# Six product buffers and three GpSimd products per sixteen state-space steps

## The chip, the cores and the metric

One core of one Trainium2 chip runs the whole program in one launch. The metric is the device time of the launch in microseconds (us). The core has TensorE (PE in the profile), VectorE (DVE), ScalarE (ACT), GpSimd (POOL) and the sync engine (SP), each with its own instruction stream; semaphores order them. SBUF and PSUM are the on-chip memories.

## The reference, cut to what matters

A four-layer hybrid model of attention, feed-forward and recurrent blocks on 2048 columns of 128 features. The change lies in one block of layer 2, a selective state-space (Mamba) block with 256 inner channels and 16 states per channel:

```python
def _mamba(h, ...):                       # here 2 sequences of 1024 positions
    ...
    dA = jnp.exp(jnp.einsum('bld,dn->bldn', delta, A))
    dBu = jnp.einsum('bld,bln,bld->bldn', delta, Bm, u)
    def step(hst, inp):
        dA_t, dBu_t, C_t = inp
        hst = dA_t * hst + dBu_t
        y = jnp.einsum('bdn,bn->bd', hst, C_t)
        return (hst, y)
    ...
    y = ys.transpose(1, 0, 2) + u * D
    y = y * jax.nn.silu(z)
    return y @ out_proj_w
```

## The kernel before, in words

The program goes through a plan of 25 sections; each engine has one function per section. The section of this change is `L2m`, run once. Channels lie on the 128 partitions and the 1024 positions of a sequence along the free dimension. Two sequences (b) by two halves of the channels (d) by sixteen states (j) make 64 steps, `STEPS`, numbered k = 0 to 63 (line 2369); j is k modulo 16. One step is one recurrence of 128 channels over 1024 positions, and all engines work on it in turn:

- **TensorE, `l2m_pe`, loop at line 2409.** Turn k of the loop issues, in this order: the C row of step k, spread over the partitions into PSUM (`PC_`, line 2415, "C(k)"); the addition of the product of step k-2 into the sum `MY` in PSUM by a multiplication with the identity (line 2425, "y(k-2)"); and the B row of step k+3 (line 2439, "b(k+3)"). C and b appear in the profile under the helper's line 512. Both need one two-matmul group; y is a float32 group of four matmul rows in the profile. Each waits: C(k) until `PC_` has been read by step k-1, y(k-2) for the finished product of step k-2, b(k+3) for the scan of step k, whose PSUM tile it takes.
- **ScalarE, `l2m_act`, line 2501.** In turn k it copies the B row of step k+3 from PSUM to SBUF (`BS`, line 2512; line 519 in the profile) and then writes the decay exp(A·delta) of step k+2 into the PSUM tile just freed (`DA`, line 2520). For a step whose C product is GpSimd's it first copies the C row to SBUF (`MCP`, line 2507).
- **GpSimd, `l2m_pool`, line 2611.** For each k it forms the input product delta·u·B (line 2616, "input product", `DB[k % 4]`). It waits for the copied B row of step k and for y(k-4), which is the last reader of that buffer. After input product k it forms the C product of step k-2, state times C row, if that step is GpSimd's (line 2620). At j = 7 it also forms delta·u of the next block (`du`, line 2608).
- **VectorE, `l2m_dve`, line 2572.** For each k it runs the scan over 1024 positions (line 2582), which needs the decay and the input product of step k, and then the C product in place of the input product (line 2588), unless the step is GpSimd's. A block of sixteen steps ends with one addition of u·D to the finished sum (`y_added`, line 2570; line 516 in the profile). It stands between the scan and the C product of the next block's step j = 1.

`by_pool(k)` (line 2371) names GpSimd's steps: j = 1, 5, 9, 13, four of sixteen. GpSimd's states and C rows have one buffer each (`MHP`, `MCP`), so the next of GpSimd's scans and C copies wait for its C product of four steps before. `DB` (line 2363) has four buffers of 128 by 1024 float32. `VXT` (line 465) is an SBUF tile of 2048 columns that only section `L1f` uses, which is over by then. No DMA is issued inside the loop. After the loop the last `y_added` is followed by gating, the output projection and a second product (lines 2590 to 2598), one after the other.

Of the kernel before, what the change touches and what calls it, by code (L numbers as in the profile page):

```python
# [448 lines left out]
def program(nc, plan, wall, half, pad, xin, out):  # L449
    where, _ = places(plan)  # L450
    ctx = ExitStack()
    with ctx:
# [1907 lines left out]
            return SOFT[b][:, 1024 * d:1024 * d + 1024]  # L2360

        DA = [PS[:, 2048:3072], PS[:, 0:1024]]
        DB = [TP[:, 2048:3072], TP[:, 3072:4096], AR[:, 23552:24576], AR[:, 24576:25600]]
        HS = [big(4)[:, 0:1024], big(4)[:, 1024:2048]]
        MHP, MCP = TP[:, 0:1024], TP[:, 1024:2048]
        BS = [big(1)[:, 0:1024], big(1)[:, 1024:2048]]
# [2 lines left out]
        STEPS = [(b, d, j) for b in range(2) for d in range(2) for j in range(16)]  # L2369

        def by_pool(k):
            return k % 4 == 1

        def l2m_pe(e, w, s, W):
            n, h, y = big(0), big(1), big(1)
# [33 lines left out]
            for k in range(-3, len(STEPS) + 2):  # L2409
                if 0 <= k < len(STEPS):  # L2410
                    b, d, j = STEPS[k]
                    w.wait_ge(*free[2])
                    w.wait_ge(*free[3])
                    for o in range(2):
                        t = mm(e, PC_[:, cs(o)], (H["J32"][:, 16 + j:17 + j].to_broadcast([96, 128]), BC[0:96, 1024 * b + 512 * o:1024 * b + 512 * o + 512]))
                    t.then_inc(*F.ssm_c.up((s, k)))
                    free[2] = free[3] = (F.ssm_c_copied if by_pool(k) else F.ssm_hc).on((s, k))
                if k >= 2:
                    b, d, j = STEPS[k - 2]
                    w.wait_ge(*F.ssm_hc.on((s, k - 2)))  # L2420
                    if j == 0:
                        w.wait_ge(*free[6])
                        w.wait_ge(*free[7])
                    for o in range(2):
                        t = e.matmul(MY[:, cs(o)], C("I"), DB[(k - 2) % 4][:, cs(o)], start=(j == 0), stop=(j == 15))  # L2425
                    t.then_inc(*F.ssm_y.up((s, k - 2)))
                    if j == 15:
                        free[6] = free[7] = F.ssm_y_added.on((s, b, d))
                if k + 3 < len(STEPS):
                    b, d, j = STEPS[k + 3]  # L2430
                    if k >= 0:
                        w.wait_ge(*F.ssm_scan.on((s, k)))
                    elif k == -1:
                        w.wait_ge(*F.ssm_b_copied.on((s, 0)))
                    else:
                        for p in ((0, 1), (4, 5))[k + 3]:
                            w.wait_ge(*free[p])
                    for o in range(2):
                        t = mm(e, PB_[(k + 3) % 2][:, cs(o)], (H["J32"][:, j:j + 1].to_broadcast([96, 128]), BC[0:96, 1024 * b + 512 * o:1024 * b + 512 * o + 512]))
                    t.then_inc(*F.ssm_b.up((s, k + 3)))  # L2440
# [14 lines left out]
        def l2m_act(e, w, s, W):  # L2455
            h, y = big(1), big(1)
            e.activation(MA, W("al"), ACT.Exp, bias=0.0, scale=1.0).then_inc(*F.ssm_a.up(s))
            for n_, (c, d) in enumerate(IN):
                p = bank(n_ % 8)
                w.wait_ge(*F.ssm_in.on((s, c, d)))  # L2460
                if d < 2:
                    copy(e, UP[:, d, c // 2, 3 + 512 * (c % 2):515 + 512 * (c % 2)], p)
                    e.activation(MU[:, d, cs(c)], p, ACT.Identity, bias=W("conv_b")[:, d:d + 1], scale=W("cw")[:, 4 * d + 3:4 * d + 4]).then_inc(*F.ssm_tap.up((s, c, d)))
                else:
                    e.activation(MZ[:, d - 2, cs(c)], p, ACT.Silu).then_inc(*F.ssm_z.up((s, c, d)))

            def middle(c):
                rest, q1 = LOW[c]
                w.wait_ge(*F.ssm_bc_rest.on((s, c)))
                copy(e, q1, rest).then_inc(*F.ssm_q1.up((s, c)))  # L2470
                w.wait_ge(*F.ssm_q1.on((s, c)))
                copy(e, BC[32:64, cs(c)], q1).then_inc(*F.ssm_bc_mid.up((s, c)))

            for b in range(2):
                both = (2 * b, 2 * b + 1)
                for d in range(2):
                    o = MU[:, d, 1024 * b:1024 * b + 1024]
                    w.wait_ge(*F.ssm_conv.on((s, d, b)))
                    e.activation(o, o, ACT.Silu).then_inc(*F.ssm_silu.up((s, d, b)))
                for c in both:  # L2480
                    w.wait_ge(*F.ssm_dt.on((s, c)))
                    copy(e, DTB[:, cs(c)], bank(4 * (c % 2))[0:8, :]).then_inc(*F.ssm_dt_copied.up((s, c)))
                for c in both:
                    w.wait_ge(*F.ssm_bc.on((s, c)))
                    copy(e, BC[0:32, cs(c)], bank(4 * (c % 2) + 1)[0:32, :]).then_inc(*F.ssm_bc_high.up((s, c)))
                for c in both:
                    for d in range(2):
                        w.wait_ge(*F.ssm_delta.on((s, c, d)))
                        e.activation(soft(c, d), bank(4 * (c % 2) + 2 + d), ACT.Abs, bias=W("dt_b")[:, d:d + 1]).then_inc(*F.ssm_abs.up((s, c, d)))
                for c in both:  # L2490
                    middle(c)
            for b in range(2):
                for d in range(2):
                    w.wait_ge(*F.ssm_abs.on((s, 2 * b + 1, d)))
                    e.activation(soft_half(b, d), soft_half(b, d), ACT.Exp, scale=-1.0).then_inc(*F.ssm_small.up((s, b, d)))
            for b in range(2):
                for d in range(2):
                    w.wait_ge(*F.ssm_small.on((s, b, d)))
                    e.activation(soft_half(b, d), soft_half(b, d), ACT.Ln, bias=1.0).then_inc(*F.ssm_log.up((s, b, d)))
            w.wait_ge(*F.ssm_a_negated.on(s))  # L2500
            for k in range(-3, len(STEPS)):
                if k >= 0 and by_pool(k):
                    w.wait_ge(*F.ssm_c.on((s, k)))
                    if k >= 4:
                        w.wait_ge(*F.ssm_hc.on((s, k - 4)))
                    w.wait_ge(*F.ssm_softplus.on((s, 0, 1)))
                    copy(e, MCP, PC_).then_inc(*F.ssm_c_copied.up((s, k)))
                if k + 3 < len(STEPS):
                    if k >= -1:
                        w.wait_ge(*F.ssm_bu.on((s, k + 1)))  # L2510
                    w.wait_ge(*F.ssm_b.on((s, k + 3)))
                    copy(e, BS[(k + 3) % 2], PB_[(k + 3) % 2]).then_inc(*F.ssm_b_copied.up((s, k + 3)))
                if -2 <= k < len(STEPS) - 2:
                    b, d, j = STEPS[k + 2]
                    if j == 0:
                        w.wait_ge(*F.ssm_softplus.on((s, b, d)))
                    if k >= 0:
                        w.wait_ge(*F.ssm_scan.on((s, k)))
                    w.wait_ge(*F.ssm_b_copied.on((s, min(k + 3, len(STEPS) - 1))))
                    e.activation(DA[k % 2], MD[:, d, 1024 * b:1024 * b + 1024], ACT.Exp,  # L2520
                                 scale=MA[:, 16 * d + j:16 * d + j + 1]).then_inc(*F.ssm_da.up((s, k + 2)))
            for c in ALL:
                w.wait_ge(*F.ssm_out.on((s, c)))
                copy(e, y[:, cs(c)], bank(c)).then_inc(*F.ssm_out_copied.up((s, c)))

        def l2m_dve(e, w, s, W):
# [43 lines left out]
                stt(e, MU[:, d, t_], MU[:, d, t_], W("D")[:, d:d + 1], MY, ALU.mult, ALU.add).then_inc(*F.ssm_y_added.up((s, b, d)))  # L2570

            for k, (b, d, j) in enumerate(STEPS):
                db, hs = DB[k % 4], MHP if by_pool(k) else HS[k % 2]
                if k == 0:
                    w.wait_ge(*F.ssm_softplus.on((s, 1, 1)))
                w.wait_ge(*F.ssm_da.on((s, k)))
                w.wait_ge(*F.ssm_bu.on((s, k)))
                if by_pool(k) and k >= 4:
                    w.wait_ge(*F.ssm_hc.on((s, k - 4)))
                if not by_pool(k) and k >= 2 and not by_pool(k - 2):  # L2580
                    w.wait_ge(*F.ssm_hc.on((s, k - 2)))
                e.tensor_tensor_scan(hs, DA[k % 2], db, 0.0, ALU.mult, ALU.add).then_inc(*F.ssm_scan.up((s, k)))  # L2582
# [17 lines left out]
        def l2m_pool(e, w, s, W):  # L2600
# [10 lines left out]
            for k, (b, d, j) in enumerate(STEPS):  # L2611
                w.wait_ge(*F.ssm_du.on((s, b, d)))
                w.wait_ge(*F.ssm_b_copied.on((s, k)))
                if k >= 4:
                    w.wait_ge(*F.ssm_y.on((s, k - 4)))
                e.tensor_tensor(DB[k % 4], DU[:, d, 1024 * b:1024 * b + 1024], BS[k % 2], ALU.mult).then_inc(*F.ssm_bu.up((s, k)))
                if k >= 2 and by_pool(k - 2):
                    w.wait_ge(*F.ssm_scan.on((s, k - 2)))
                    w.wait_ge(*F.ssm_c_copied.on((s, k - 2)))
                    e.tensor_tensor(DB[(k - 2) % 4], MHP, MCP, ALU.mult).then_inc(*F.ssm_hc.up((s, k - 2)))  # L2620
                if j == 7 and (b, d) != (1, 1):
                    du(*((b, 1) if d == 0 else (1, 0)))
            for c in ALL:
                w.wait_ge(*F.ssm_y_added.on((s, c // 2, 1)))
# [498 lines left out]
```

## Time and profile before

| what | value |
|---|---|
| median of 3 runs | 4387.26 us (4381.35 to 4872.67) |
| the profiled execution, its own time | 4381.53 us |
| its span, first to last instruction | 4379.8 us |
| TensorE clock granted over the span | 0.918 of full speed |
| scans of the loop, first to last start | 2364.88 to 2588.55 us |
| VectorE, busy share of the span | 68% |
| GpSimd, busy share of the span | 29% |
| TensorE, busy share of the span | 88% |

The shares are averages over 25 sections with different limits; the loop is about 5% of the span. In the rows below a time is us from the start of the span, then the length in us; `[x <-E]` says that the engine sat idle for x us before and that engine E ended it. `xN` means that N instructions are merged into the row.

### The profile page before, as it was taken

How to read it: one execution, taken by the hardware profiler on the slowest of the kernel's cores; microseconds unless marked ns; L12 is line 12 of the kernel's file. 1: busy time of each engine (PE TensorE's matmuls, PEld its weight loads, DVE VectorE, ACT ScalarE, POOL GpSimd, SP SyncE). 2: the span in 40 equal slices, each digit the busy share in tenths (PEclk: the TensorE clock that was granted, in tenths of full speed). 3: DMA queues.
4: the chain of work that ended last, by engine and by line, in shares of the span. 5: the costliest groups of instructions: out<-in, count | busy, mean ns of one | idle time of the engine just before them, and what ended most of it. 6: DMA issues, size and time to landing. Idle time of an engine off the chain costs nothing.

```text
span 4379.8 us, 63073 instructions
## 1 busy us (share of the span) xinstructions
PE 3866.0 (88%) x22574; PEld 1863.3 (43%) x22576; DVE 2956.8 (68%) x7834; ACT 2377.7 (54%) x4077; POOL 1260.1 (29%) x1851
## 2 busy tenths in 40 slices
PE   8899968999889988998886888999998999969999
PEld 5222335555422235555552235555554334433343
DVE  4899665777589967777446984666667863378732
ACT  3477743566447765666446654454543773327732
POOL 1100022333220013333023872111114323433334
PEclk8799978899979998999987998999997999979999
DMA  1100002222020012221000000000001100011000
GB/s 56 25 20 16 15 35 77 58 57 58 18 64 19 16 48 64 57 56 44 6 11 0 0 9 9 9 18 9 18 32 27 29 11 0 32 25 25 15 0 10
DMA packets 57937, 120.47 MB, mean 28 GB/s; under 512 B 17140, under 2 KB 17140, under 8 KB 56344
## 3 DMA queue, kind: packets, MB, share of 16 engines
q1 hardware_dynamic: 56472, 114.87, 9.9%
q8 instruction: 179, 2.93, 0.3%
q10 hardware_dynamic: 1152, 1.57, 0.2%
q14 instruction: 134, 1.10, 0.1%
HBM read 40.88 MB, written 1.05 MB: 10 GB/s over the span
## 4 chain that ended last, share of the span: by engine, by line
PE 54%; DVE 26%; ACT 6%; POOL 5%; issue 5%; SPq 2%; DMA 1%; ACTq 0%; POOLq 0%; DVEq 0%
PE PS L512 31%; DVE SM L1275 7%; PE PS L1185 7%; PE PS L1137 5%; PE PS L2782 3%; DVE AR L516 2%; PE PS L1167 2%; PE PS L539 1%; SPq L2090 1%; POOL SV L609 1%; DVE AR L2582 1%; DVE AR L597 1%; DVE AR L1986 1%; PE PS L2425 1%; DVE TP L1272 1%
## 5 line engine op out<-in xcount | busy, mean ns | idle before, releaser
L512 PE MATMUL PS<-AR,WS 128*128 128x512 f32 (+1 forms) x2112 | 1050.2, 636 | 75.2 <-DVE AR L516 28.7
L1237 ACT ACTIVATE AR<-PS 128x1024 f32<-128x1024 f32 (+3 forms) x896 | 788.8, 931 | 205.3 <-PE PS L1167 201.2
L1275 DVE TENSOR_REDUCE SM<-PS 128x1 f32<-128x512 f32 x1280 | 803.1, 683 | 72.9 <-PE PS L1137 71.6
L519 ACT ACTIVATE AR<-PS 128x512 f32<-128x512 f32 (+6 forms) x568 | 358.4, 635 | 512.1 <-PE PS L512 422.1
L512 PEld LDWEIGHTS PS<-AR,WS 128*128 128x128 f32 (+1 forms) x2112 | 399.1, 200 | 528.1 <-issue 400.1
L1137 PE MATMUL PS<-AR 51*128 51x512 bf16 (+3 forms) x1792 | 508.2, 383 | 62.6 <-DVE SM L1275 15.9
L1185 PE MATMUL PS<-AR 128*32 128x512 f32 (+3 forms) x3584 | 447.2, 571 | 2.5 <-POOL AR L1327 1.9
L1928 ACT ACTIVATE AR<-AR,SM 128x128 f32<-128x128 f32 x512 | 248.0, 486 | 265.1 <-DVE SM L516 262.3
L1137 PEld LDWEIGHTS PS<-AR 51*128 51x128 bf16 x1792 | 133.2, 94 | 598.5 <-DVE SM L1275 404.4
L1167 PE MATMUL PS<-AR 51*128 51x512 bf16 (+3 forms) x1792 | 288.7, 366 | 8.3 <-ACT AR L1237 5.3
L512 PE MATMUL PS<-AR,H 115*115 115x128 bf16 (+3 forms) x912 | 219.1, 314 | 72.8 <-POOL MBT L1319 14.4
L2059 POOL TENSOR_TENSOR AR<-AR,SM 128x256 f32<-128x256 f32 x256 | 162.7, 636 | 380.7 <-DVE SM L1994 362.2
L1313 POOL CAST MBT<-SM 128x8 bf16<-128x8 f32 x128 | 28.2, 220 | 832.0 <-DVE SM L1278 691.2
L607 POOL TENSOR_SCALAR SV<-LNS 128x4 f32<-128x4 f32 x148 | 28.8, 194 | 816.9 <-DVE LNS L590 560.1
L2856 DVE TENSOR_TENSOR AR<-AR,PS 128x512 f32<-128x512 f32 x128 | 87.4, 687 | 255.2 <-PE PS L512 255.2
L1272 DVE CUSTOM_DVE_ANT_0 TP<-PS,H 128x384 f32<-128x384 f32 (+3 forms) x512 | 226.1, 486 | 41.0 <-PE PS L1137 35.7
L516 DVE SCALAR_TENSOR_TENSOR AR<-PS,WS,AR 128x512 f32<-128x512 f32 x148 | 109.7, 747 | 186.5 <-PE PS L512 159.1
L2870 POOL TENSOR_TENSOR AR<-AR 128x512 f32<-128x512 f32 x128 | 159.4, 1268 | 230.0 <-ACT AR L519 230.0
L512 PE MATMUL PS<-AR 128*128 128x16 f32 (+3 forms) x920 | 196.0, 363 | 27.9 <-DVE AR L914 10.9
L2066 POOL TENSOR_TENSOR AR<-AR,TP 128x512 f32<-128x512 f32 x128 | 162.2, 1267 | 183.5 <-DVE TP L516 183.5
L512 PE MATMUL PS<-WS,AR 128*128 128x256 f32 (+4 forms) x640 | 194.5, 445 | 18.8 <-DVE TP L516 9.2
L512 PEld LDWEIGHTS PS<-AR,H 115*115 115x115 bf16 (+3 forms) x912 | 97.3, 121 | 243.1 <-POOL MBT L1319 48.0
(321 smaller groups left out, 6888.4 us busy)
## 6 DMA issues: line engine op xcount, KB each, us to landing
TP<-RAW SPq DMA_DIRECT2D x512, 64.0 KB, 2.0
AR<-AR SPq DMA_DIRECT2D x720, 32.0 KB
VXT<-AR SPq DMA_DIRECT2D x120, 128.0 KB, 2.4
WS<-wall SPq DMA_DIRECT2D x4, 3654.5 KB, 11.2
WS<-wall SPq DMA_DIRECT2D x8, 902.5 KB, 4.4
WS<-wall SPq DMA_DIRECT2D x2, 3334.5 KB, 10.8
WS<-wall SPq DMA_DIRECT2D x1, 2384.0 KB, 9.1
WS<-wall SPq DMA_DIRECT2D x1, 1543.5 KB, 6.1
```

What stands on the lines that cost most here:

```text
L512: t = e.matmul(o, l, r, start=(n == 0), stop=(n == len(pairs) - 1))
L516: return e.scalar_tensor_tensor(out=o, in0=a, scalar=s, in1=b, op0=f1, op1=f2)
L519: return e.activation(o, i, ACT.Copy, scale=1.0)
L1137: e.matmul(bank(p, m), l, r, start=True, stop=True).then_inc(*F.at_scores_max.up((s, k, i, rr, k0, g)))
L1167: t = e.matmul(sv[:, g, off:512], l, r, start=True, stop=True)
L1185: t = e.matmul(bank(7)[32 * j:32 * j + 32, t0:t1], V[:, 8 * b + kti, v0:v0 + 32], pv[:, j % 2, t0:t1], start=(kti == 0), stop=(kti == nk - 1))
L1237: e.activation(pv[:, :, off:512], sv[:, :, off:512], ACT.Exp, scale=scale).then_inc(*F.at_exp.up((s, u, p2)))
L1272: e.tensor_tensor_reduce(out=slot(5 + len(masked) % 3, m), in0=bank(ring(n + g), m), in1=H["MASKED"][:, 512 - m:512], scale=1.0, scalar=-3 ...
L1275: e.tensor_reduce(top, bank(ring(n + g), m), AX.X, ALU.max).then_inc(*F.at_max.up((s, k, i, rr, k0, g)))
L1928: t = e.activation(pw[:, z, :], pw[:, z, :], ACT.Exp, bias=nm[:, 2 + z:3 + z], scale=rq[:, z:z + 1], accum_out=nm[:, 4 + z:5 + z])
L2059: e.tensor_tensor(pw, pw, nm[:, 4:6].unsqueeze(2).to_broadcast([128, 2, 128]), ALU.mult).then_inc(*F.win_p.up((s, u - 1)))
L2066: e.tensor_tensor(d, d, slot(4 + j % 4), ALU.add).then_inc(*F.head_sum.up((s, g, j)))
```

## The change

The ring `DB` grows from four buffers to six; the two new ones lie in `VXT`. All index and wait arithmetic of the ring goes from 4 to 6. GpSimd takes the C product at j = 2, 6 and 13 in place of 1, 5, 9 and 13; the waits for its single state and C row buffers name the step of GpSimd that came before. `du` moves from j = 7 to j = 10.

```diff
-        DB = [TP[:, 2048:3072], TP[:, 3072:4096], AR[:, 23552:24576], AR[:, 24576:25600]]
+        DB = [TP[:, 2048:3072], TP[:, 3072:4096], AR[:, 23552:24576], AR[:, 24576:25600], VXT[:, 0:1024], VXT[:, 1024:2048]]
...
         def by_pool(k):
-            return k % 4 == 1
+            return k % 16 in (2, 6, 13)
+
+        def pooled_ahead(k):
+            return max(m for m in range(-3, k) if by_pool(m))
...
-                        t = e.matmul(MY[:, cs(o)], C("I"), DB[(k - 2) % 4][:, cs(o)], start=(j == 0), stop=(j == 15))
+                        t = e.matmul(MY[:, cs(o)], C("I"), DB[(k - 2) % 6][:, cs(o)], start=(j == 0), stop=(j == 15))
...
-                    if k >= 4:
-                        w.wait_ge(*F.ssm_hc.on((s, k - 4)))
+                    if k >= 3:
+                        w.wait_ge(*F.ssm_hc.on((s, pooled_ahead(k))))
...
-                db, hs = DB[k % 4], MHP if by_pool(k) else HS[k % 2]
+                db, hs = DB[k % 6], MHP if by_pool(k) else HS[k % 2]
...
-                if by_pool(k) and k >= 4:
-                    w.wait_ge(*F.ssm_hc.on((s, k - 4)))
+                if by_pool(k) and k >= 3:
+                    w.wait_ge(*F.ssm_hc.on((s, pooled_ahead(k))))
...
-                if k >= 4:
-                    w.wait_ge(*F.ssm_y.on((s, k - 4)))
-                e.tensor_tensor(DB[k % 4], DU[:, d, 1024 * b:1024 * b + 1024], BS[k % 2], ALU.mult).then_inc(*F.ssm_bu.up((s, k)))
+                if k >= 6:
+                    w.wait_ge(*F.ssm_y.on((s, k - 6)))
+                e.tensor_tensor(DB[k % 6], DU[:, d, 1024 * b:1024 * b + 1024], BS[k % 2], ALU.mult).then_inc(*F.ssm_bu.up((s, k)))
...
-                    e.tensor_tensor(DB[(k - 2) % 4], MHP, MCP, ALU.mult).then_inc(*F.ssm_hc.up((s, k - 2)))
-                if j == 7 and (b, d) != (1, 1):
+                    e.tensor_tensor(DB[(k - 2) % 6], MHP, MCP, ALU.mult).then_inc(*F.ssm_hc.up((s, k - 2)))
+                if j == 10 and (b, d) != (1, 1):
```

## Rows read from the trace of the kernel before

**Rows 1.** Window of one round: length, busy us of PE, PEld, DVE, ACT, POOL; clock

```profile
2481.13:2539.09 57.96, 47.89 (x130) 17.42 (x128) 51.42 (x30) 38.04 (x36) 48.89 (x22) 0.94 0.00 1
```

**Rows 2.** Waits of VectorE in the loop: total us, times, longest us

```profile
DVE AR L2582 <- POOL TP L2616: 12.5, 11, 2.8
DVE AR L2588 <- PE PS L512: 6.7, 4, 1.9
DVE AR L516 <- PE PS L2425: 4.3, 4, 3.6
DVE AR L2582 <- ACT PS L2520: 1.3, 4, 0.6
```

**Rows 3.** Timeline of VectorE: start us, length us, instruction

```profile
2364.88 2.29 DVE L2582 TENSOR_TENSOR_SCAN AR<-PS,TP 128x1024 f32<-128x1024 f32 x1
...
2379.26 2.29 DVE L2582 TENSOR_TENSOR_SCAN AR<-PS,TP 128x1024 f32<-128x1024 f32 x1 [0.57 <-ACT PS L2520]
...
2484.59 2.28 DVE L2582 TENSOR_TENSOR_SCAN TP<-PS,TP 128x1024 f32<-128x1024 f32 x1
2487.09 1.28 DVE L516 SCALAR_TENSOR_TENSOR AR<-AR,WS,PS 128x1024 f32<-128x1024 f32 x1 [0.22 <-PE PS L2425]
2488.29 2.28 DVE L2582 TENSOR_TENSOR_SCAN AR<-PS,AR 128x1024 f32<-128x1024 f32 x1
...
2495.20 2.28 DVE L2582 TENSOR_TENSOR_SCAN AR<-PS,TP 128x1024 f32<-128x1024 f32 x1
2497.51 1.22 DVE L2588 TENSOR_TENSOR TP<-AR,PS 128x1024 f32<-128x1024 f32 x1
2498.65 2.28 DVE L2582 TENSOR_TENSOR_SCAN TP<-PS,TP 128x1024 f32<-128x1024 f32 x1
2500.85 2.26 DVE L2582 TENSOR_TENSOR_SCAN AR<-PS,AR 128x1024 f32<-128x1024 f32 x1
...
2510.65 2.29 DVE L2582 TENSOR_TENSOR_SCAN AR<-PS,TP 128x1024 f32<-128x1024 f32 x1 [2.82 <-POOL TP L2616]
...
2520.47 1.22 DVE L2588 TENSOR_TENSOR AR<-AR,PS 128x1024 f32<-128x1024 f32 x1 [1.90 <-PE PS L512]
...
2525.93 2.29 DVE L2582 TENSOR_TENSOR_SCAN AR<-PS,TP 128x1024 f32<-128x1024 f32 x1 [0.47 <-POOL TP L2616]
...
2590.87 1.22 DVE L2588 TENSOR_TENSOR AR<-AR,PS 128x1024 f32<-128x1024 f32 x1
2595.69 1.28 DVE L516 SCALAR_TENSOR_TENSOR AR<-AR,WS,PS 128x1024 f32<-128x1024 f32 x1 [3.60 <-PE PS L2425]
```

**Rows 4.** Timeline of GpSimd around one long wait of VectorE

```profile
2497.81 2.36 POOL L2616 TENSOR_TENSOR AR<-AR 128x1024 f32<-128x1024 f32 x1 [1.10 <-PE PS L2425]
2501.26 2.35 POOL L2616 TENSOR_TENSOR AR<-AR 128x1024 f32<-128x1024 f32 x1 [1.10 <-PE PS L2425]
2503.58 2.35 POOL L2620 TENSOR_TENSOR TP<-TP 128x1024 f32<-128x1024 f32 x1
2505.89 2.35 POOL L2608 TENSOR_TENSOR AR<-AR 128x1024 f32<-128x1024 f32 x1
2508.21 4.63 POOL L2616 TENSOR_TENSOR TP<-AR 128x1024 f32<-128x1024 f32 x2
```

**Rows 5.** Timeline of TensorE: y, b, the wait before a slow stretch, the last y

```profile
2495.78 1.88 PE L2425 MATMUL PS<-AR,CS 128*128 128x512 f32 x4
2497.54 0.60 PE L512 MATMUL PS<-AR,H 96*128 96x512 bf16 x2
...
2513.00 0.70 PE L512 MATMUL PS<-AR,H 96*128 96x512 bf16 x2 [2.45 <-DVE AR L2582]
...
2592.06 3.60 PE L2425 MATMUL PS<-AR,CS 128*128 128x512 f32 x8
```

**Rows 6.** Timeline of ScalarE: the copy of one B row (step 22)

```profile
2494.78 1.02 ACT L519 ACTIVATE AR<-PS 128x1024 f32<-128x1024 f32 x1 [1.22 <-PE PS L512]
```

**Rows 7.** Granted TensorE clock (first figure after the busy times) after that wait

```profile
2512.00:2516.00 4.00, 2.45 (x6) 0.99 (x7) 3.97 (x3) 2.93 (x4) 3.16 (x2) 0.67 0.00 0
2516.00:2520.00 4.00, 4.00 (x8) 1.44 (x7) 2.57 (x2) 1.32 (x3) 1.15 (x1) 0.50 0.00 0
```

## The prediction

> **What bounds the kernel now.** I read the page first, then one round of the loop by engine, the waits of VectorE, and the timelines of one round. Of 57.96 us of a round VectorE is busy 51.42, GpSimd 48.89, TensorE 47.89, ScalarE 38.04 [rows 1]. The reader is to see that no engine is full and that VectorE, the fullest, idles 6.5 us a round. Its waits say why: 12.5 us of scans waiting for GpSimd's input product, 6.7 us of C products waiting for TensorE, 1.3 us for ScalarE, and at block ends 4.3 us for the sum, 3.6 of it behind the last step [rows 2].
>
> Where nothing is late VectorE sets the pace. A step whose C product is its own takes 2495.20 to 2498.65, 3.46 us (3.45 in this pair); a step of GpSimd's takes 2498.65 to 2500.85, 2.20 us [rows 3]. The waits come from GpSimd's release. Input product 22 starts at 2497.81 because it waited for y(18); the B row of step 22 had been copied by 2494.78 + 1.02 = 2495.80 [rows 4, 6]. The buffer held it back for 2.0 us, not the data.
>
> I call **lead** the time by which an input product starts before it must. It must start 2.44 us before its scan (2508.21 to 2510.65) [rows 3, 4]. Input product 22 has 2500.85 - 2.44 - 2497.81 = 0.60 us of lead. Instructions of GpSimd follow each other at 2.31 us (2503.58, 2505.89, 2508.21) [rows 4]. At j = 7 three stand in a row, input product 23, C product 21 and du: 6.93 us against a step of 3.46. So 0.6 + 3.46 - 6.93 = -2.9, and the scan of step 24 waits 2.82 [rows 3]. With C product but no du it is 0.6 + 3.46 - 4.62 = -0.56, and step 28 waits 0.47 [rows 3]. TensorE is the third link: it sat 2.45 us behind the long wait [rows 5], after which its granted clock went from full to half, 0.67 and then 0.50 in two stretches of 4 us [rows 7], and the C row of step 26 came 1.90 us late [rows 3]. The rounds k = 16 to 31 and 32 to 47 each show this pattern, the first one too; the last has no du and no such clock fall.
>
> **The change part by part.**
>
> *Six buffers.* Input product k waits for y(k-6), which is two steps older. The next limit is the copied B row. Scan 19 started one own step before scan 20, at 2495.20 - 3.46 = 2491.74; the B row of step 22 was there at 2495.80, 4.06 us later, and a hand-over takes some 0.1 (2.44 less the 2.35 of an input product), so 4.16 us [rows 3, 4, 6]. So the lead can be at most D - 2.44 - 4.16 = D - 6.6, where D is the time from scan k-3 to scan k: 3.78 us with three steps of VectorE's own (10.38), 2.52 with one of GpSimd's among them (9.12).
>
> *Placing 2, 6, 13 and du at 10.* Each step changes the lead by VectorE's step less what GpSimd issues in it: +1.15 (3.46 - 2.31) ordinarily, -0.11 at a step of GpSimd's (2.20 - 2.31), -1.16 (3.46 - 4.62) two steps after one (j = 4, 8, 15) and at j = 10; always capped as above. Started at j = 13 with 3.65: j = 14: 2.52; 15: 2.52; 0: 1.36; 1: 2.51; 5: 2.5; 6: 3.7; 7 and 8: 2.52; 9: 1.36; 10: 2.51; 11: 1.35; 12: 2.50; 13: 3.65 again (2, 3 and 4 lie above 3.6). It never goes below 1.35, so no scan waits for GpSimd. The 12.5 us go, and with them the wait that put TensorE to half clock. What is late next is nothing in GpSimd; VectorE's own work sets the pace.
>
> *One C product goes back to VectorE.* A round has 13 own steps and 3 of GpSimd's: +1.26 us (3.46 - 2.20). GpSimd loses one of 21 instructions a round. In-order neighbours: TensorE reaches y(k) of a GpSimd step in turn k+2, some 0.6 us after the scan of k+2 starts; with the lead at j = 15, 2.52, GpSimd's C product is then done 0.3 us before that scan, so b and C behind y are not held up. At j = 4 and 8 it is the same or earlier. The single `MHP` and `MCP` are free at least four steps before they are wanted, as before.
>
> *y_added.* It stood behind a GpSimd scan (j = 1) and now stands behind an own scan and ahead of its C product. 2484.59 to 2487.09 to 2488.29 [rows 3]: 2.50 + 1.20 = 3.70, that is 1.50 more than 2.20. Now 2.50 + 1.20 + 1.14 (product to next scan, 2497.51 to 2498.65) = 4.84, 1.38 more than 3.46. It happens in three rounds. What is queued behind it on VectorE is C product 17, and for that waits C(18) on TensorE: a gap of some 2.0 us there (b ends about 2.9 us, C(18) starts 4.98 us after scan 17 starts), three times. I cost it at 0.5 us in all: if the clock falls to half in it, y(16) and C(19) are late, bounded by 0 (clock stays, or slack takes it) and by 1.90 + 0.47 = 2.4 us each [rows 3]; TensorE is behind only by what the low stretch takes, GpSimd no longer waits for y, so I take a value near the lower end.
>
> *Two waits' new form, the new place of two buffers.* No cost: the waits name steps long done, and a scan that reads `AR` or `TP` takes 2.26 to 2.29 us alike [rows 3]; another SBUF tile costs between -0.03 and +0.03 us a scan, 0 taken.
>
> *The sum.* The first four steps stay: scans 0 to 4 from 2364.88 to 2379.26 hold the start at half clock, and three own steps and one of GpSimd's stand there before and after [rows 3]. From step 4: ten own and two of GpSimd's, 10 × 3.46 + 2 × 2.20 = 39.0, to step 16 at 2418.26. Three rounds of 12 × 3.46 + 4.84 + 3 × 2.20 = 52.96 (before: 57.96) end at 2577.14. Before, that point was 2590.87 + 1.14 = 2592.01 [rows 3]: 14.9 us less. Tail: before, y(62) began at 2592.06 and took 3.60 with y(63), since y(61) ahead of it had to wait for GpSimd's last C product; the last y_added started 4.82 us after the last C product did [rows 3, 5]. After, y(61) is done 2.34 us and y(62) 4.10 us into the last step, y(63) 1.88 later at 5.98, while the last product starts at 2.32: 3.70 with the semaphore, 1.1 less. In all 14.9 + 1.1 - 0.5 = 15.5 us. Against the profiled execution, 4381.53 us, that is 4366 us. That execution lies at the lower of the runs shown and 5.7 us under their median, 4387.26, so the range reaches further up than down.
>
> **A rule of the Trainium skill.** Behind the one long gap of 2.45 us the granted clock halved [rows 5, 7]. TensorE: Matmul & The Clock Gate (HAM oscillation — how this bites in real kernels) says that a matmul stream which keeps stopping for others pays the fall and the recovery again each time. The rows agree for the du gap; by the rule the 2.0 us gap behind y_added would do the same, which is the first rival.
>
> **The rivals.**
> 1. *The clock falls behind every y_added and costs in full.* For: a gap of 2.0 us is near 2.45, and that one fell in all of three rounds. Against: TensorE works up to 2.9 us into that step, and the clock was 1.00 over most of the loop with waits of 0.65 each step. Three times 2.4 us in place of the 0.5: 4366 + 6.7 = 4373 us.
> 2. *The buffers don't lengthen the lead.* Something behind y(k-4), the copied B row on ScalarE, holds the input product as long, and the lead stays 0.6. Then four places (j = 5, 9, 11, 0) wait 0.56 us: 2.2 us a round, four rounds, 9 us: 4375 us. Against: B row 22 was there 2.0 us before its product [rows 4, 6].
> 3. *Slower: only VectorE's work changes.* The waits a round, 2.82 + 1.90 + 0.47 and some 0.75 more at step 26 and the round's end, are kept by the in-order queues of TensorE, and VectorE gets 1.26 us more a round: 4 × 1.26 = 5 us, 4387 us. It decides where less than 1.3 of the some 6 us go. Against: the lead arithmetic gives both waits of before within 0.1 us. Of the Trainium skill, Perfetto Trace Analysis (Identifying the Most-Contended Engine) would have the engine with the highest occupancy relieved first; that is VectorE here, and the change loads it, so by the page it would be this rival's 4387.
>
> That the change does nothing would need y(k-4) not to be what input products wait for, and the 1.10 us that products 22 and 23 wait for the line of y would have to be read wrongly [rows 4].
>
> **How the numbers follow.** Forecast 0.79, first rival 0.09, second 0.07, third 0.03, something else (another clock history in the other 24 sections) 0.02. The forecast's own range is 4360 (no cost behind y_added; the start without the 1.8 us that its 14.38 hold over 3 × 3.46 + 2.20; some 3 us of a kinder clock behind the loop) to 4372 (4366 and the 5.7 us between profiled execution and median). With the first two rivals' times, and the same spread above, the range is 4357 to 4384. A measurement can tell about 2%, 88 us; VectorE's whole idle time in the loop is some 25 us [rows 2], so faster by over 2% has 0.01, within 2% 0.98, slower by over 2% 0.01.
>
> **What would show it.** Right: rounds of 53.0 us between scans 16, 32 and 48; no wait of L2582 for GpSimd over 0.1 us after the first steps; GpSimd's waits for L2425 gone, in their place waits for ScalarE's B row; clock 1.00 through the former du stretch; the last y_added 3.7 us after the last C product starts. Wrong: scans at j = 5, 9, 11 or 0 waiting for GpSimd (second rival), C products at j = 3 or 4 waiting for TensorE at a clock of 0.50 (first), a round of 58 us or more (third).

## The result and the profile after

| | before | after |
|---|---|---|
| median of the runs made together | 4384.53 us | 4366.14 us |
| profiled execution, its own time | 4381.53 us | 4366.17 us |
| span | 4379.8 us | 4364.4 us |

The ratio after to before is 0.9958, with a 95% interval from 0.9945 to 0.9972. That is faster by 18 us (12 to 24), far inside the 2% that were called no change and clear of zero. 4366 us had been forecast. One run of the kernel before took 4872.67 us and is left out of the ratio as a slow run.

I split each span at the first scan of the loop (step 0) and at the last addition of u·D: what runs ahead of the loop, the loop, and what runs behind it.

| | ahead | loop | behind |
|---|---|---|---|
| before | 2364.9 | 230.8 | 1784.1 |
| after | 2367.4 | 216.8 | 1780.2 |

The loop gave 14.0 us. The other 1.4 us of the spans' difference of 15.4 come from code that is the same in both kernels: 2.5 us later into the loop and 3.9 us less behind it.

The two full rounds after, k = 16 to 31 and k = 32 to 47, answer to [rows 1]; the columns are the window, its length, busy us of PE, PEld, DVE, ACT and POOL, and the granted clock:

```profile
2420.82:2474.71 53.89, 45.74 (x128) 16.83 (x128) 52.29 (x31) 37.17 (x36) 46.63 (x21) 0.97 0.00 0
2474.71:2527.55 52.84, 44.33 (x128) 16.15 (x128) 52.21 (x32) 37.18 (x36) 46.55 (x21) 1.00 0.00 1
```

A round took 57.96 us and takes 52.84, or 53.89 where the clock fell for a time. VectorE's busy time rose by 0.8 us, and its idle time fell from 6.5 to 0.6 us in the second of the two. It is now the bound: 52.2 of 52.8 us.

VectorE's waits in the loop, the list that answers to [rows 2]:

```profile
DVE AR L516 <- PE PS L2428: 3.1, 4, 2.4
DVE AR L2591 <- PE PS L512: 1.9, 2, 1.2
DVE AR L2585 <- ACT PS L2523: 1.5, 3, 0.6
DVE TP L2591 <- PE PS L512: 0.7, 1, 0.7
```

The 12.5 us of scans waiting for GpSimd are gone to the last one. What is left is the start (1.2 and 0.6 us), the end (2.4), 0.22 us ahead of each earlier addition of u·D, and two places where a C product waits for TensorE and the next scan for ScalarE.

VectorE's timeline, to be read beside [rows 3]: the first steps, one block end with the wait behind it, the starts of rounds, and the last step.

```profile
2367.37 2.29 DVE L2585 TENSOR_TENSOR_SCAN AR<-PS,TP 128x1024 f32<-128x1024 f32 x1
...
2381.90 2.29 DVE L2585 TENSOR_TENSOR_SCAN AR<-PS,VXT 128x1024 f32<-128x1024 f32 x1 [0.60 <-ACT PS L2523]
...
2424.28 2.28 DVE L2585 TENSOR_TENSOR_SCAN AR<-PS,VXT 128x1024 f32<-128x1024 f32 x1
2426.78 1.28 DVE L516 SCALAR_TENSOR_TENSOR AR<-AR,WS,PS 128x1024 f32<-128x1024 f32 x1 [0.22 <-PE PS L2428]
2427.98 1.22 DVE L2591 TENSOR_TENSOR VXT<-AR,PS 128x1024 f32<-128x1024 f32 x1
2429.11 2.28 DVE L2585 TENSOR_TENSOR_SCAN TP<-PS,TP 128x1024 f32<-128x1024 f32 x1
2431.31 2.27 DVE L2585 TENSOR_TENSOR_SCAN AR<-PS,TP 128x1024 f32<-128x1024 f32 x1
2434.24 1.22 DVE L2591 TENSOR_TENSOR TP<-AR,PS 128x1024 f32<-128x1024 f32 x1 [0.66 <-PE PS L512]
2435.80 2.29 DVE L2585 TENSOR_TENSOR_SCAN AR<-PS,AR 128x1024 f32<-128x1024 f32 x1 [0.34 <-ACT PS L2523]
...
2580.57 1.22 DVE L2591 TENSOR_TENSOR AR<-AR,PS 128x1024 f32<-128x1024 f32 x1
2584.18 1.28 DVE L516 SCALAR_TENSOR_TENSOR AR<-AR,WS,PS 128x1024 f32<-128x1024 f32 x1 [2.40 <-PE PS L2428]
```

The step with the block end takes 2429.11 - 2424.28 = 4.83 us. Scans that read the new tile `VXT` take the same 2.28 to 2.29 us. Behind the block end C product 19 comes 0.66 us late.

GpSimd around du (line 2611), which answers to [rows 4], and one ordinary input product later in the round; below them the scan of the step whose input product starts at 2454.95:

```profile
2450.34 2.36 POOL L2619 TENSOR_TENSOR AR<-AR 128x1024 f32<-128x1024 f32 x1
2452.65 2.36 POOL L2611 TENSOR_TENSOR AR<-AR 128x1024 f32<-128x1024 f32 x1
2454.95 2.36 POOL L2619 TENSOR_TENSOR AR<-AR 128x1024 f32<-128x1024 f32 x1
2457.27 4.68 POOL L2619 TENSOR_TENSOR VXT<-AR 128x1024 f32<-128x1024 f32 x2
...
2466.31 2.35 POOL L2619 TENSOR_TENSOR TP<-AR 128x1024 f32<-128x1024 f32 x1 [1.11 <-ACT AR L519]
```

```profile
2458.71 2.28 DVE L2585 TENSOR_TENSOR_SCAN AR<-PS,AR 128x1024 f32<-128x1024 f32 x1
```

GpSimd passes du without a pause and without making a scan wait, and where an input product does wait it now waits for ScalarE's copy of the B row (but for one wait of 0.2 us), no longer for y. The lead behind du, at j = 11, is 2458.71 - 2454.95 - 2.44 = 1.32 us, where 1.35 had been worked out. Read in the same way, the leads of this round at j = 0, 8, 9 and 13 are 1.33, 2.51, 1.34 and 3.60 us, for 1.36, 2.52, 1.36 and 3.65.

TensorE behind the block end, with the same columns as [rows 5], and the granted clock in windows of 4 us:

```profile
2426.62 0.61 PE L512 MATMUL PS<-AR,H 96*128 96x512 bf16 x2
2429.25 0.61 PE L512 MATMUL PS<-AR,H 96*128 96x512 bf16 x2 [2.03 <-DVE VXT L2591]
2429.69 2.89 PE L2428 MATMUL PS<-VXT,CS 128*128 128x512 f32 x4
```

```profile
2424.00:2428.00 4.00, 2.81 (x8) 0.99 (x8) 3.78 (x4) 2.69 (x3) 2.39 (x2) 1.00 0.00 0
2428.00:2432.00 4.00, 2.75 (x6) 1.16 (x7) 4.00 (x4) 2.49 (x3) 2.88 (x2) 0.80 0.00 0
2432.00:2436.00 4.00, 4.00 (x11) 1.59 (x10) 3.00 (x3) 2.14 (x2) 3.18 (x2) 0.77 0.00 0
```

C(18) stands behind C product 17, and that behind the addition of u·D: TensorE sits 2.03 us, the clock falls, and y(16) takes 2.89 us instead of 1.88. In the long wait of before [rows 7] the clock was low for longer.

### The profile page after: what moved, and what is told of

Its sections match the earlier page's. It is cut to its first block, busy times and chain, and to the rows that moved or that the text cites. A ratio compares the mean times of both kernels' runs of the same rounds, so it can differ in the third digit from the quotient of the medians.

```text
span 4364.4 us, 63064 instructions
## 1 busy us (share of the span) xinstructions
PE 3847.7 (88%) x22574; PEld 1859.5 (43%) x22576; DVE 2960.0 (68%) x7838; ACT 2373.8 (54%) x4073; POOL 1249.4 (29%) x1847
## 3 DMA queue, kind: packets, MB, share of 16 engines
HBM read 40.88 MB, written 1.05 MB: 10 GB/s over the span
## 4 chain that ended last, share of the span: by engine, by line
PE 55%; DVE 27%; ACT 6%; issue 5%; POOL 4%; SPq 1%; DMA 1%; ACTq 0%; POOLq 0%; DVEq 0%
PE PS L512 32%; DVE SM L1275 7%; PE PS L1185 7%; PE PS L1137 5%; PE PS L2785 3%; DVE AR L2585 2%; DVE AR L516 2%; PE PS L1167 2%; PE PS L539 1%; POOL SV L609 1%; DVE AR L597 1%; PE PS L1897 1%; DVE AR L1986 1%; DVE TP L1272 1%; SPq L2090 1%
## 5 line engine op out<-in xcount | busy, mean ns | idle before, releaser
L512 PE MATMUL PS<-AR 128*128 128x16 f32 (+3 forms) x920 | 193.4, 360 | 27.9 <-DVE AR L914 10.9
## 6 DMA issues: line engine op xcount, KB each, us to landing
WS<-wall SPq DMA_DIRECT2D x4, 3654.5 KB, 11.1
```

Of the source, the lines that this page charges most:

```text
L512: t = e.matmul(o, l, r, start=(n == 0), stop=(n == len(pairs) - 1))
```

## The experiments

All times of loops and rounds are from the profiled execution of the run; "loop" is as above. Ratios are to the kernel before on the same chip, with 95% intervals.

**Which part makes the gain: six buffers alone.** The edit is to the changed kernel.

```diff
-            return k % 16 in (2, 6, 13)
+            return k % 16 in (1, 5, 9, 13)
...
-                if j == 10 and (b, d) != (1, 1):
+                if j == 7 and (b, d) != (1, 1):
```

> Six buffers alone: GpSimd keeps j = 1, 5, 9, 13 and du stays at j = 7. Lead theory (an input product is held by the last reader of its buffer; six buffers raise the lead's cap from 0.6 to 2.5 us): the three instructions in a row at j = 7 now cost 2.5 + 3.46 - 6.93 = -0.95, so the scan at j = 8 waits about 1.0 us in place of 2.8, the waits of 0.5 us at j = 0, 4, 12 go, no long gap on TensorE, clock 1.00. A round is 12 x 3.46 + 3 x 2.20 + 3.70 + 0.95 = 52.8 us, and from the first scan to the last addition of u*D 213 us, against 230.8 before and 216.8 after: this part alone does better than the whole change. Rival (the new places make the gain, buffers don't lengthen the lead): rounds of 58 us, 231 us.

Measured: rounds of 52.72 and 52.72 us, loop 212.7 us, ratio 0.9936 (0.9918 to 0.9955). VectorE at the du step of the second round:

```profile
2444.88 2.29 DVE L2585 TENSOR_TENSOR_SCAN AR<-PS,TP 128x1024 f32<-128x1024 f32 x1 [0.92 <-POOL TP L2619]
```

The wait at j = 8 is 0.92 us, where 0.95 had been worked out, and there is no other wait for GpSimd in the round. The buffers lengthen the lead by what the arithmetic says, and this part alone shortens the loop by 18.1 us, more than the whole change (14.0).

**The places alone, on four buffers.** The edit takes `VXT` out of `DB` and sets 6 back to 4 in the changed kernel.

```diff
-        DB = [TP[:, 2048:3072], TP[:, 3072:4096], AR[:, 23552:24576], AR[:, 24576:25600], VXT[:, 0:1024], VXT[:, 1024:2048]]
+        DB = [TP[:, 2048:3072], TP[:, 3072:4096], AR[:, 23552:24576], AR[:, 24576:25600]]
...
-                if k >= 6:
-                    w.wait_ge(*F.ssm_y.on((s, k - 6)))
+                if k >= 4:
+                    w.wait_ge(*F.ssm_y.on((s, k - 4)))
```

> The new places (j = 2, 6, 13, du at 10) with four buffers. Lead theory: cap 0.6 us behind each step of GpSimd's, so the scans at j = 0, 5 and 9 wait 0.55 us each; a round is 52.96 + 1.7 + 0.3 = 54.9 us, with up to 1.3 more where the clock falls behind the addition of u*D; 222 to 227 us from the first scan to the last such addition. Rival (places alone make the gain): no wait for GpSimd, rounds of 53 to 54 us, 217 us as after.

Measured: rounds of 54.69 and 54.72 us, loop 222.6 us, ratio 0.9974 (0.9960 to 0.9987). The waits of VectorE for GpSimd in the loop, and two of them:

```profile
DVE AR L2585 <- POOL TP L2619: 5.8, 11, 0.6
```

```profile
2445.69 2.29 DVE L2585 TENSOR_TENSOR_SCAN AR<-PS,TP 128x1024 f32<-128x1024 f32 x1 [0.50 <-POOL TP L2619]
...
2458.85 2.29 DVE L2585 TENSOR_TENSOR_SCAN AR<-PS,TP 128x1024 f32<-128x1024 f32 x1 [0.53 <-POOL TP L2619]
```

All eleven waits are at j = 5, 9 and 0, of 0.50 to 0.60 us, as the lead of 0.6 us gives them. The gain of 8.2 us is less than half of what the buffers bring alone.

The addition of u·D stands here as in the changed kernel, and TensorE has the same gap behind it in all three blocks; the first, and the granted clock from behind the start to the end of the loop:

```profile
2436.15 0.61 PE L512 MATMUL PS<-AR,H 96*128 96x512 bf16 x2 [2.03 <-DVE TP L2591]
```

```profile
2388.00:2594.00 206.00, 169.24 (x479) 62.25 (x480) 195.22 (x112) 134.98 (x128) 173.17 (x76) 1.00 0.00 1
```

The clock did not fall behind any of the three, and behind them no C product waits for TensorE and no scan for ScalarE.

**du alone moved, on four buffers and the old places** (j = 7 to j = 10 in the kernel before).

> The kernel before with du alone moved, j = 7 to j = 10; four buffers, GpSimd at 1, 5, 9, 13. Lead theory: lead stays at 0.6, so the extra instruction still costs a wait where it stands: scans at j = 8, 11, 12 and 0 wait 0.5, 0.5, 1.2 and 0.5 us; rounds of 55.0 us, 222 us from the first scan to the last addition of u*D. If the long row of three was all that mattered (it and the clock fall behind it, 2.82 + 1.90 + 0.22 + 0.47 us a round): rounds of 52.6 us, 214 us. If du costs the same wherever it stands: 58 us, 231 us.

Measured: rounds of 54.81 and 54.45 us, loop 221.2 us, ratio 0.9968 (0.9958 to 0.9979). In the second round:

```profile
2461.08 2.29 DVE L2585 TENSOR_TENSOR_SCAN AR<-PS,AR 128x1024 f32<-128x1024 f32 x1 [0.24 <-POOL AR L2619]
...
2465.69 2.29 DVE L2585 TENSOR_TENSOR_SCAN AR<-PS,TP 128x1024 f32<-128x1024 f32 x1 [1.07 <-POOL TP L2619]
...
2469.63 2.29 DVE L2585 TENSOR_TENSOR_SCAN TP<-PS,TP 128x1024 f32<-128x1024 f32 x1 [0.39 <-ACT PS L2523]
```

The lead theory's round is 0.2 to 0.5 us too long; the waits at j = 8 (0.53) and 12 (1.07) are where it puts them, that at 11 is 0.24 instead of 0.5, and at 0 there is none in two of three rounds, while ScalarE's decay is late at 13 and 14. In just these two rounds the granted clock fell behind a gap of 1.84 us on TensorE, while it waited for GpSimd's C product 25 (0.57 in a window of 4 us); in the third round the same gap stands and the clock stayed. The second round and the third:

```profile
2463.34 3.50 PE L2428 MATMUL PS<-TP,CS 128*128 128x512 f32 x4 [1.84 <-POOL TP L2623]
...
2518.16 1.98 PE L2428 MATMUL PS<-TP,CS 128*128 128x512 f32 x4 [1.84 <-POOL TP L2623]
```

```profile
2463.00:2467.00 4.00, 3.66 (x6) 1.52 (x7) 2.90 (x3) 0.24 (x1) 2.61 (x3) 0.57 0.00 0
2518.00:2522.00 4.00, 3.84 (x11) 1.83 (x12) 2.89 (x3) 1.30 (x3) 4.00 (x3) 1.00 0.00 0
```

Neither "the long row was all" (52.6) nor "du costs the same anywhere" (58) holds. Taking the three instructions in a row apart, without a buffer, is worth 9.6 us.

**The mis-sized term: the addition of u·D behind the C product of j = 1.**

```diff
-                if j == 1 and k > 1:
-                    y_added(k - 2)
                 if not by_pool(k):
                     ...
                     e.tensor_tensor(db, hs, PC_, ALU.mult).then_inc(*F.ssm_hc.up((s, k)))
+                if j == 1 and k > 1:
+                    y_added(k - 2)
```

> The changed kernel, with the addition of u*D one place later on VectorE, behind the C product of j = 1 instead of ahead of it. Theory: the waits of 0.66 and 0.34 us after scan 19 and of 0.67 and 0.60 us after scan 51 come from a TensorE gap of 2 us behind that addition; here C(18) no longer waits behind it, the gap is 0.7 us, the clock stays 1.00 from step 4 on, all rounds are 52.8 us and the loop is 214.0 us against 216.8. Rival (these waits come from the start of a block, du or the ring of six): they stay, rounds of 52.7 to 54.0 us, 216.3 us.

Measured: rounds of 52.64 and 52.66 us, loop 213.9 us, ratio 0.9944 (0.9925 to 0.9963). TensorE behind the same block end:

```profile
2421.34 0.61 PE L512 MATMUL PS<-AR,H 96*128 96x512 bf16 x2 [0.65 <-DVE VXT L2589]
2422.53 1.98 PE L2428 MATMUL PS<-VXT,CS 128*128 128x512 f32 x4 [0.58 <-DVE AR L516]
```

The one gap of 2.03 us has become two of 0.65 and 0.58, y(16) takes 1.98 us, and behind step 4 no wait is left but the last. Of the 2.9 us, some 0.6 come from the order itself (52.84 - 52.65, three times); 2.3 are the waits behind the fallen clock.

**More work for GpSimd, with the lead in view.** Six buffers; the first keeps four C products at j = 1, 5, 9, 13 with du at j = 4, the second gives it five at j = 1, 4, 7, 10, 13 with du at j = 3.

> Six buffers, GpSimd keeps its four C products at j = 1, 5, 9, 13, du at j = 4, where the lead is largest. Lead theory: leads of 2.9 at j = 4, 1.7 at 5, 1.6 at 6, 2.5 at 7, 1.4 at 8 and never below 1.3, so no scan waits for GpSimd; VectorE's own work is 12 x 3.46 + 3 x 2.20 + 3.70 = 51.8 us a round; 209.8 us from the first scan to the last addition of u*D, 7.0 us less than after. Rival (three products of sixteen are the most that GpSimd can take without holding up the scans): waits for GpSimd at j = 8 and 12, rounds of 52.7 us as with six buffers alone, 212.7 us.

> Six buffers, five C products on GpSimd at j = 1, 4, 7, 10, 13, du at j = 3. VectorE's own work would be 11 x 3.46 + 4 x 2.20 + 3.70 = 50.6 us a round, GpSimd's 22 instructions at 2.31 are 50.8 us. Lead theory: the lead drains by 0.2 to 0.3 us a round and stays just above or at zero from j = 4 on, waits of at most 0.3 us, rounds of 50.9 us, 206 us for the loop. Rival (GpSimd near full brings the old waits back through TensorE, which stands in order behind its C products): rounds of 52 to 53 us, 211 us or more, and TensorE at half clock at times.

Measured with four: rounds of 51.71 and 51.70 us, loop 209.6 us, no wait for GpSimd; ratio 0.9969 (0.9957 to 0.9981). With five: rounds of 50.72 and 50.91 us, loop 205.7 us, ratio 0.9933 (0.9919 to 0.9947). Both rivals fall. With five GpSimd has no idle time left, a round of the run with five buffers below:

```profile
2412.92:2463.66 50.74, 45.34 (x128) 16.05 (x128) 50.06 (x30) 38.71 (x38) 50.74 (x23) 1.00 0.00 0
```

VectorE is busy 50.06 and GpSimd 50.74 of 50.74 us: the two are nearly level, with GpSimd the fuller. A sixth product would make it the bound by the same count (23 instructions at 2.31 us are 53.1 us); that was not run.

**Is the sixth buffer needed?** Five buffers in place of six, once in the kernel with the addition behind the C product, once with five products on GpSimd.

```diff
-        DB = [..., VXT[:, 0:1024], VXT[:, 1024:2048]]
+        DB = [..., VXT[:, 0:1024]]
...
-                if k >= 6:
-                    w.wait_ge(*F.ssm_y.on((s, k - 6)))
+                if k >= 5:
+                    w.wait_ge(*F.ssm_y.on((s, k - 5)))
```

> The changed kernel with the addition of u*D behind the C product of j = 1 (as the run before it of that form) and five buffers in place of six. Lead theory: y(k-5) ends 2.6 us after scan k-3 starts, the copied B row is there after 4.16 us, so the fifth buffer already takes the buffer out of the way and the sixth does nothing: rounds of 52.7 us, 213.9 us, the same within 0.3 us. Rival (each buffer adds to the lead): waits for GpSimd come back, rounds of 53.5 us or more.

> Five buffers and five C products on GpSimd (j = 1, 4, 7, 10, 13, du at j = 3). Lead theory: the fifth buffer is enough, y(k-5) ends at most 3.1 us after scan k-3 starts where the copied B row takes 4.16: rounds of 50.7 to 50.9 us, loop 205.7 us as with six. Rival (with GpSimd full the sixth buffer is needed): waits for GpSimd at scans two steps behind its own, rounds of 51.5 us or more. Against the kernel before, 25 us of the loop.

Measured: rounds of 52.65 and 52.64 us and a loop of 213.95 us, against 213.94 with six; with five products rounds of 50.74 and 50.89 us and a loop of 205.71 us against 205.74, ratio 0.9931 (0.9911 to 0.9952). The sixth buffer does nothing for the loop in either. The first of the two was run only once, so its whole time, 4375.34 us, says nothing.

**du in one of GpSimd's own steps.** Four products, six buffers, du at j = 5.

> Six buffers, four C products on GpSimd at j = 1, 5, 9, 13, du at j = 5 in place of 4. Lead theory: 3.8 at j = 5 falls to 1.4 at 6, 2.5 at 7, 1.4 at 8: no wait, rounds of 51.7 us, loop 209.6 us as with du at 4. Rival (du in a step of GpSimd's own, which takes VectorE 2.20 us only, holds up the next scan): a wait at j = 6, rounds of 52.5 us or more.

Measured: rounds of 51.70 and 51.69 us, loop 209.9 us. Only in the first round, where the lead is still building up, does a scan wait:

```profile
2388.50 2.29 DVE L2585 TENSOR_TENSOR_SCAN AR<-PS,TP 128x1024 f32<-128x1024 f32 x1 [0.17 <-POOL TP L2619]
```

**Does the kernel follow its loop?** The changed kernel again, on one chip with the two runs last named.

> The changed kernel once more, on one chip with the two that follow, to see how far whole times follow the loop. Theory (a gain in the loop is a gain of the kernel, the rest scatters with TensorE's granted clock in other sections): loop 213.9 to 217.5 us, as the clock falls behind none to three of the additions of u*D; the two others 4 to 11 us below it in the loop and, within some 6 us of scatter, in whole time. Rival (what the loop gains is lost again behind it): whole times of all three within 3 us.

| run | ahead | loop | behind | median | ratio to before |
|---|---|---|---|---|---|
| changed kernel again | 2364.7 | 216.8 | 1777.5 | 4361.1 | 0.9959 (0.9944 to 0.9973) |
| four products, du at 5 | 2368.2 | 209.9 | 1781.1 | 4360.9 | 0.9957 (0.9940 to 0.9974) |
| five products, five buffers | 2358.3 | 205.7 | 1775.1 | 4350.2 | 0.9931 (0.9911 to 0.9952) |

Five products follow: 11.1 us in the loop, 10.9 in the median. Four products do not: 6.9 us less in the loop and 0.2 in the median; the four-product run with du at 4 did no better (0.9969). In the profiled executions the difference lies in the parts ahead and behind, 3.5 and 3.6 us, whose code is the same. Single executions scatter by more than 7 us in those parts (below). Chance alone is still a poor answer, since the medians show it twice: median less loop is 4151.0 us with du at 5 against 4144.3 for the changed kernel, over seven and eight runs, and on another chip 4156.4 with du at 4 against 4147.7 for the kernel before, over six and twelve. So for four products the rival (what the loop gains is lost again outside it) stands, and its cause wasn't found. The fastest versions found are the two with five products, level with each other in the loop and in the ratio (0.9931 and 0.9933) and ahead of both kernels; five buffers do for them.

## Why the prediction was right, and where it was not

- **GpSimd's release as the cause of the waits: right, and shown.** The lead arithmetic gives the waits of the changed kernel (none), its leads to within 0.1 us at the places read above, and, as closely, the waits of the buffers alone (0.92 for 0.95) and of the places alone (0.50 to 0.60 for 0.55). With du alone moved it misses at two places, 0.24 for 0.5 at j = 11 and, in the two rounds in which the clock fell, none for 0.5 at j = 0. The prediction's step numbers 18 to 28 are sixteen too low: its rows lie in the round k = 32 to 47, which starts at 2481.13 [rows 1]. The arithmetic goes by j alone, so nothing hangs on that.
- **VectorE's own work as the next bound: right.** A round of 52.96 us was worked out, 52.84 came where the clock held. Steps 4 to 16 took 38.92 us for 39.0.
- **The start kept: right within 0.15 us** (14.53 for 14.38).
- **The tail: right.** The last addition starts 3.61 us after the last C product for 3.70; 1.2 us gained for 1.1.
- **The addition of u·D behind its block: the gap and the fall of the clock came, the size was wrong.** The prediction said of the gap of some 2.0 us on TensorE "I cost it at 0.5 us in all". The gap is 2.03 us; the clock fell behind two of three, at 1.05 us (53.89 - 52.84) and about 1.3 us (the waits of 0.67 and 0.60 at steps 51 and 52), 2.3 us in all. That is about a third of the 7 us of the first rival. With the addition moved the gap is gone, and the fall and the waits with it. The gap alone is not enough, though: with the places on four buffers the same three gaps of 2.03 us stand and the clock never falls. So how many falls come could not be told from the rows, and why it was two of three stays open.
- **The sum: 15.5 us forecast for the loop, 14.0 measured.** The fall of the clock took 1.8 us more than its 0.5; rounds 0.12 us shorter than worked out gave some 0.4 back. That the profiled execution is 15.4 us shorter all the same is luck: 1.4 us came from code outside the loop.
- **The rivals.** The first happened in part: two falls instead of three, at about half of the 2.4 us each. The second, a limit behind the buffers that keeps the lead at 0.6, is refuted by six buffers alone. The third, more work with the same waits, is refuted by the rounds.
- **What the prediction did not ask** is which part pays. Its own arithmetic holds the answer: four products and six buffers give 51.8 us a round of VectorE's work against 53.0 with three. The C product given back to VectorE is a loss in the loop, bought for a lead that a better place for du gives without it.

The Trainium skill, Perfetto Trace Analysis (Identifying the Most-Contended Engine), says of the engine with the highest occupancy: "Optimize this engine first." The third rival read that as taking work off it, and this reading failed here: the change loaded VectorE by 0.8 us a round and still took 5.1 us off the round, since the round had 6.5 us of waiting in it. Once the waits were gone, taking work off VectorE paid in the loop (rounds of 51.7 us with four products on GpSimd, 50.7 with five).

## What to carry to other kernels

Where a slower helper feeds the engine that sets the pace, work out the helper's lead step by step: add what a step of the pacing engine takes, subtract what the helper issues in it, and cap the sum by what releases the helper. That gives the number of buffers (up to the next limit, here five), the place for extra work (where the lead is largest) and the helper's share (until both engines are level). Test the parts of a change alone: here one part alone shortened the loop by more than all of them together. And compare the whole time as well: four products gained 7 us on the changed kernel in the loop and nothing in the whole.

## What the runs showed of the hardware

In the changed kernel TensorE has a gap of 2.02 to 2.03 us behind each block end. The granted clock fell behind the first and the third and not behind the second, and so it did in a second execution, with the same waits of 0.66, 0.34, 0.67 and 0.60 us. With the places alone on four buffers three gaps of 2.03 us stand in the same places and the clock fell behind none; with du alone moved it fell behind two of three gaps of 1.84 us, and in the kernel before behind all three of 2.45 us. In the runs with no gap over 0.9 us behind the first three steps of the loop, six buffers alone and the addition behind the C product among them, it never fell before the last addition. Equal gaps with nearly equal work around them can thus end either way; what decides it isn't shown.

The parts outside the loop scatter more than this change is worth. The loop's start lay between 2358.3 and 2375.7 us in twelve profiled executions whose code up to there is the same. The scatter begins early; TensorE's granted clock (first figure after the busy times) from 36 to 51 us, in the kernel before and then in the one with six buffers alone:

```profile
36.00:51.00 15.00, 13.59 (x53) 9.76 (x54) 7.44 (x29) 4.08 (x9) 0.00 (x0) 0.59 0.00 1
```

```profile
36.00:51.00 15.00, 13.64 (x75) 8.41 (x74) 11.76 (x33) 4.53 (x8) 0.00 (x0) 1.00 0.00 1
```

At 0.59 TensorE did 53 matmuls in that time, at 1.00 it did 75. The loops themselves repeat to 0.03 us (216.81 and 216.79 for the changed kernel twice; 213.94 and 213.95, 205.74 and 205.71 for pairs that differ in the sixth buffer alone). The medians of whole runs don't follow as closely: six buffers alone gained 18.1 us in the loop and 26.5 in the median, four products with du at 4 gained 21.2 and 12.5. For a change of this size the stretch that it touches is the finer measure, and the whole time shows what is left of it.
